# A decoder of two layers: rows sorted by expert during the attention before, and the expert loop rebuilt on plain reads

### Which function is being tuned?

```python
def _L1_attn_ref(src, ...):                        # 16 heads of 64, softmax over the 32 sequences of one position
    q, k, v = split(src @ in_proj_weight.T + in_proj_bias)
    return softmax(q k^T / 8) v @ out_proj_weight.T + out_proj_bias
def _L1_xattn_ref(x1, x2, W, b):
    return x1 @ W1.T + (x2 @ W2.T).sum(1) / 64 + b
def _L1_ffn_ref(x, gamma, beta, router_w, W1, W2):
    res = x
    xn = (x - mu) * rsqrt(var + EPS) * gamma + beta
    logits = xn @ router_w.T
    probs = softmax(logits / TEMP)
    w, idx = top_k(probs, 2)                       # 2 of 8 experts for each token
    wdense = sum(one_hot(idx, 8) * w[..., None], axis=-2)
    h = silu(einsum('btd,edf->betf', xn, W1))      # 128 -> 512
    y = einsum('betf,efd->betd', h, W2)            # 512 -> 128
    return einsum('bte,betd->btd', wdense, y) + res
# x: 32 x 64 x 128, fp32; every stage is followed by a layer norm
x = _layernorm(x + _L0_attn_ref(x, ...))
x = _layernorm(x + _L0_xattn_ref(x, ctx_1024, ctx_1024, ...))
x = _layernorm(x + _L0_ffn_ref(x, ...))
x = _layernorm(x + _L1_attn_ref(x, ...))
x = _layernorm(x + _L1_xattn_ref(x, ctx_1024, ...))
x = _layernorm(x + _L1_ffn_ref(x, ...))
```

### What does the change do?

In the attention pipeline the parts behind the attention run with shorter lags (gate at 3 steps in place of 6, tokens at 3 in place of 5, linear at 2 in place of 3). New parts follow the gate for each tile: the two best experts, their masks, a running count over the tiles, and a matmul that ranks each row within its expert. GpSimd then sends each row twice, with the number of its target beside it, to an area of its expert in DRAM (`sorted`, 135 tiles of 128 rows of 130 numbers), by an indirect DMA to single elements. That tensor is cleared at the start of the kernel by a DMA from a tile of zeros. `last_experts` then computes only which area tile and which expert each of the 39 slots has. SyncE reads the rows of a slot with a plain DMA (ring of 8), and the first weights of the slot's expert with another (ring of 4, 256 KB each), in place of all experts' first weights in SBUF. The first weights are stationary and the rows move, so that the hidden values come out feature-major and the four transposes fall away. The loop is written out in full in place of a hardware loop.

```diff
+AREA_TILES, SPARE_TILES = NT, SLOTS - 2 * NT
+SORTED_TILES = NE * AREA_TILES + SPARE_TILES
+SLOTS_SPARE = 15
...
                 nc.tensor.transpose(ps_b, normed[:, t % 2], c["ident"]).then_inc(back_done, 1)
+            def linear(t):
+                bank_free(t + 2, t + 1, t, t - 1)
+                nc.tensor.matmul(ps_l, xt[:, t % 2], w["x_w1"], start=True, stop=True).then_inc(lin_done, 1)
+            def tokens_t(t):
+                pe.wait_ge(z_ready, 2 * t + 1)
+                bank_free(t + 3, t + 2, t + 2, t)
+                nc.tensor.transpose(ps_z, rows[:, t, 1:1 + P], c["ident"]).then_inc(z_done, 1)
             def project(t):
...
             def gate(t):
-                till(pe, y_ready, t + 6, NT)
-                till(pe, lin_ready, t + 4, NT)
-                till(pe, xnt_ready, t + 2, NT)
-                nc.tensor.matmul(ps_g[:, NE * t:NE * t + NE], xnt[:, t % 2], w["router"], start=True, stop=True).then_inc(gate_done, 1)
-            in_steps(NT, (1, scores), (2, forms(0)), (-3, linear), (0, weighted), (2, forms(1)), (-5, tokens_t), (2, forms(2)), (-2, back),
-                     (1, residual_t), (2, forms(3)), (-6, gate), (0, project))
+                pe.wait_ge(xnt_ready, t + 1)
+                till(pe, u_out[0], 2 * (t + 3) + 2, 2 * NT)
+                till(pe, place_ready, t, NT)
+                nc.tensor.matmul(ps_g, xnt[:, t % 2], w["router"], start=True, stop=True).then_inc(gate_done, 1)
+            def rank(t):
+                if t == 0:
+                    pe.wait_ge(tables_ready, 4)
+                pe.wait_ge(chosen_ready, t + 1)
+                till(pe, before_ready, t, NT)
+                till(pe, u_out[0], 2 * (t + 4) + 1, 2 * NT)
+                till(pe, picked_ready, t, NT)
+                nc.tensor.matmul(ps_k, earlier[:], chosen[:, t % 2], start=True, stop=False)
+                nc.tensor.matmul(ps_k, every[:], before[:, t % 2], start=False, stop=True).then_inc(rank_done, 1)
+                if t == NT - 1:
+                    pe.wait_ge(before_ready, NT)
+                    pe.wait_ge(u_out[1], 2 * NT)
+                    nc.tensor.matmul(ps_n, every[:], before[:, NT % 2], start=True, stop=True).then_inc(c["counted"], 1)
+            in_steps(NT, (2, forms(0)), (1, scores), (-2, back), (2, forms(1)), (0, weighted), (-2, linear), (2, forms(2)),
+                     (1, residual_t), (-3, tokens_t), (-4, rank), (2, forms(3)), (-3, gate), (0, project))
...
-            in_steps(NT, (2, context_sum), (-1, statistics), (1, context_out), (1, softmax), (-3, statistics_lin), (0, weighted_out),
-                     (2, form_out), (1, sums), (1, residual), (-1, scaling), (1, probs_t), (-4, scaling_lin))
+            def choose(t):
+                dve.wait_ge(gate_done, t + 1)
+                nc.vector.max(ranked[:, t, :], ps_g).then_inc(ranked_ready, 1)
+                dve.wait_ge(ranked_ready, t + 1)
+                nc.vector.max_index(place[:, t % 2, :], ranked[:, t, :], ps_g).then_inc(place_ready, 1)
+            def masks(t):
+                dve.wait_ge(place_ready, t + 1)
+                till(dve, mask_ready, 2 * t, 2 * NT)
+                nc.vector.tensor_copy(placef[:], place[:, t % 2, 0:2]).then_inc(mask_ready, 1)
+                dve.wait_ge(mask_ready, 2 * t + 1)
+                till(dve, chosen_ready, t - 1, NT)
+                nc.vector.tensor_tensor(mask[:, t % 2], c["iota"].unsqueeze(1).broadcast_to([P, 2, NE]),
+                                        placef[:].unsqueeze(2).broadcast_to([P, 2, NE]), ALU.is_equal).then_inc(mask_ready, 1)
+            def pick(t):
+                dve.wait_ge(rank_done, t + 1)
+                nc.vector.tensor_tensor(picked[:], mask[:, t % 2], ps_k.unsqueeze(1).broadcast_to([P, 2, NE]), ALU.mult).then_inc(picked_ready, 1)
+                dve.wait_ge(picked_ready, t + 1)
+                nc.vector.reduce_sum(slotf[:], picked[:], axis=AX.X).then_inc(slot_step, 1)
+                dve.wait_ge(slot_step, 2 * t + 1)
+                nc.vector.scalar_tensor_tensor(slot[:, t, :], slotf[:], float(P + 2), c["iota"][:, 0:2], ALU.mult, ALU.add).then_inc(slot_step, 1)
+            in_steps(NT, (-3, rows_out), (-1, statistics), (1, context_out), (1, softmax), (2, form_out), (-2, linear_out), (0, weighted_out),
+                     (-3, last_residual), (-1, scaling), (1, residual), (1, sums), (-2, moments_lin), (-4, pick), (-3, choose), (1, probs_t), (-3, masks))
...
+            def tables(t):
+                if t == 2:
+                    nc.gpsimd.tensor_copy(earlier[:], c["earlier"]).then_inc(tables_ready, 1)
+                    nc.gpsimd.tensor_copy(every[:], c["all"]).then_inc(tables_ready, 1)
+                    nc.gpsimd.tensor_copy(before[:, 0], c["starts"]).then_inc(tables_ready, 1)
+                    nc.gpsimd.tensor_copy(rows[:, :, 0:P + 2:P + 1], c["numbers"]).then_inc(tables_ready, 1)
...
+            def counts(t):
+                if t == 0:
+                    pool.wait_ge(tables_ready, 4)
+                pool.wait_ge(mask_ready, 2 * t + 2)
+                till(pool, rank_done, t, NT)
+                nc.gpsimd.tensor_tensor(chosen[:, t % 2], mask[:, t % 2, 0], mask[:, t % 2, 1], ALU.add).then_inc(chosen_ready, 1)
+                pool.wait_ge(chosen_ready, t + 1)
+                till(pool, before_ready, t, NT)
+                nc.gpsimd.tensor_tensor(before[:, (t + 1) % 2], before[:, t % 2], chosen[:, t % 2], ALU.add).then_inc(before_ready, 1)
+            def scatter(t):
+                if t == 0:
+                    pool.wait_ge(filled[0], filled[1])
+                pool.wait_ge(z_ready, 2 * t + 1)
+                pool.wait_ge(slot_step, 2 * t + 2)
+                for k in range(2):
+                    nc.gpsimd.nop(nofuse=True)
+                    nc.gpsimd.indirect_dma_start(sorted_dram.rearrange("n (d one) -> (n d) one", one=1), bass.IndirectOffsetOnAxis(slot[:, t, k:k + 1], axis=0),
+                                                 rows[:, t, k:k + P + 1], None).then_inc(scattered, 16)
+            in_steps(NT, (-1, keep_residual), (3, tokens), (3, tables), (1, normalise), (-3, counts), (-4, scatter))
...
+        RX, RW, RY = 8, 4, 4
+        xs, xst = sb("xs", [P, RX, P + 2]), sb("xst", [P, 2, P])
+        w1, hid = sb("w1", [P, RW, FF]), sb("hid", [P, 2, NF, P])
+        target, ys = sb("target", [P, SLOTS], U32), sb("ys", [P, RY, P])
...
+            sp.wait_ge(step, AREA)
+            sp.wait_ge(c["scattered"], 16 * 2 * NT)
+            def rows_in(t):
+                if t >= RX:
+                    sp.wait_ge(xst_done, t - RX + 1)
+                    sp.wait_ge(target_ready, t - RX + 1)
+                at = sp.value_load(area[0:1, t:t + 1], min_val=0, max_val=NE * AREA_TILES + SPARE_TILES - 1)
+                src = sorted_dram.rearrange("(a p) d -> a p d", p=P)[bass.ds(at, 1)].rearrange("a p d -> p (a d)")
+                sp.dma_start(xs[:, t % RX, :], src).then_inc(xs_in[t % RX], 16)
+            def weights_in(t):
+                if t >= RW:
+                    sp.wait_ge(hid_done, t - RW + 1)
+                e = sp.value_load(owner[0:1, t:t + 1], min_val=0, max_val=NE - 1)
+                sp.dma_start(w1[:, t % RW, :], w1_dram[bass.ds(e, 1)].rearrange("e p f -> p (e f)")).then_inc(w1_in[t % RW], 16)
+            in_steps(SLOTS, (2, rows_in), (0, weights_in))
...
-                for k in range(2):
-                    src = results[0:2 * B * S, :].rearrange("(k t p) d -> k p t d", k=2, p=P)[k, :, tiles_of, :]
-                    sp.dma_start(taken[:, tiles_of, k, :], src).then_inc(taken_in[g], 16)
+                for half in range(2):
+                    tiles_of = slice(GROUP * g + 2 * half, GROUP * g + 2 * half + 2)
+                    src = results[SLOTS_SPARE * P:, :].rearrange("(t p k) d -> p t (k d)", k=2, p=P)[:, tiles_of, :]
+                    sp.dma_start(taken[:, tiles_of].rearrange("p t k d -> p t (k d)"), src).then_inc(taken_in[g], 16)
             outputs(sp, range(0, NT, 2))
...
-            for n in range(2 * NT):
-                if n % PART == 0:
-                    pe.wait_ge(step, SPLITF + 2 * (n // PART + 1))
-                    pe.wait_ge(in_tile_ready, 2 * (n // PART + 1))
-                last = nc.tensor.matmul(ps_i[:, 0:2 * SLOTS], at_place[:, n, :], takes[:, n].rearrange("p a s -> p (a s)"),
-                                        start=n == 0, stop=n == 2 * NT - 1)
-            last.then_inc(inverted, 1)
...
+            def tokens_t(t):
+                pe.wait_ge(xs_in[t % RX], nth(t, RX))
+                till(pe, xst_ready, t - 1)
+                nc.tensor.transpose(ps_x[t % 2][:, 0:P], xs[:, t % RX, 1:1 + P], c["ident"]).then_inc(xst_done, 1)
...
+            def hidden(t):
+                pe.wait_ge(w1_in[t % RW], nth(t, RW))
                 pe.wait_ge(xst_ready, t + 1)
-                ge(pe, silu_ready, t - 1)
```

(104 more changed lines are left out.)

299 lines of the change are left out of this document (89 added, 210 removed).

### What did one profiled run look like?

How to read it: one execution, slowest core, us unless ns; L and a number is a source line. 1 busy time by engine, 2 the same in 40 slices (tenths; PEclk the granted TensorE clock), 3 DMA queues, 4 the chain that set the end, 5 groups by cost and what they waited for, 6 DMA issues and landing times. The chain is left out here.

```text
span 603.8 us, 16844 instructions
## 1 busy us (share of the span) xinstructions
PE 509.4 (84%) x5647; PEld 381.7 (63%) x5648; DVE 389.0 (64%) x1116; ACT 297.6 (49%) x726; POOL 226.0 (37%) x327
## 2 busy tenths in 40 slices
PE   3899999999879998599999999997612999999900
PEld 2677778788664444477878888885501667777600
DVE  3568888887637888455768687777395244444444
ACT  2679999888635544243445353543300334344304
POOL 2236766645221222211212112111026377777523
PEclk9879999999959999599999999998755699999965
DMA  6600000000026000000000000000100111111152
GB/s 202 271 3 4 4 4 4 4 3 4 3 74 206 1 0 0 1 1 2 1 2 2 18 2 1 20 2 0 36 1 9 27 52 48 52 52 48 39 153 69
DMA packets 17922, 21.51 MB, mean 36 GB/s; under 512 B 2272, under 2 KB 14560, under 8 KB 17472
## 3 DMA queue, kind: packets, MB, share of 16 engines
q1 hardware_dynamic: 14304, 14.99, 7.6%
q0 software_dynamic: 2496, 5.12, 3.1%
q10 hardware_dynamic: 1056, 0.52, 0.3%
HBM read 15.96 MB, written 4.65 MB: 34 GB/s over the span
## 5 line engine op out<-in xcount | busy, mean ns | idle before, releaser
L748 PEld LDWEIGHTS bank<-seq_xg,fold_form 128*128 128x128 f32 x512 | 64.1, 199 | 26.0 <-issue 23.7
L748 PE MATMUL bank<-seq_xg,fold_form 128*128 128x128 f32 x512 | 72.3, 291 | 1.3 <-POOL seq_xg L991 1.2
L795 PE MATMUL bank<-fold_mix,seq_u 128*128 128x128 f32 x512 | 62.2, 281 | 0.0
L795 PEld LDWEIGHTS bank<-fold_mix,seq_u 128*128 128x128 f32 x512 | 60.1, 196 | 0.0
L1156 PEld LDWEIGHTS bank<-last_w,ffn_hidt 128*128 128x128 f32 x312 | 41.7, 195 | 19.0 <-issue 19.0
L1170 ACT ACTIVATE ffn_xst<-bank,late 128x128 f32<-128x128 f32 x39 | 17.8, 457 | 66.4 <-PE bank L1123 66.4
L996 POOL TENSOR_TENSOR seq_probn<-seq_prob,seq_rsum 128x512 f32<-128x512 f32 x16 | 16.8, 1049 | 79.7 <-DVE seq_rsum L855 79.7
L1344 POOL DMA_INDIRECT results<-ffn_ys,ffn_target x39 | 38.6, 989 | 20.5 <-DVE ffn_ys L1297 6.5
L1337 POOL DMA_INDIRECT ffn_xs<-rows,ffn_source x39 | 38.0, 975 | 21.4 <-issue 13.4
L1138 PE MATMUL bank<-last_w,ffn_xst 128*128 x78 | 45.1, 662 | 0.0
L1156 PE MATMUL bank<-last_w,ffn_hidt 128*128 x312 | 42.2, 279 | 0.4 <-issue 0.4
(11 more groups left out here) (238 smaller groups left out, 1134.7 us busy)
## 6 DMA issues: line engine op xcount, KB each, us to landing
last_w<-in_w SPq DMA_DIRECT2D x16, 256.0 KB, 5.0
late<-in_late SPq DMA_DIRECT2D x1, 3459.5 KB, 13.9
ffn_taken<-results SPq DMA_DIRECT2D x8, 256.0 KB, 5.0
xt_a<-in_xt SPq DMA_DIRECT2D x1, 1024.0 KB, 5.4
ct<-in_ct SPq DMA_DIRECT2D x1, 1024.0 KB, 8.8
rows<-xt_b SPq DMA_DIRECT2D x4, 256.0 KB, 2.3
ffn_xs<-rows,ffn_source POOLq DMA_INDIRECT x39, 2.6
results<-ffn_ys,ffn_target POOLq DMA_INDIRECT x39, 2.3
```

The costliest lines, as they stand in the source:

```text
L748: last = nc.tensor.matmul(ps_a[n % 2][:, P * j:P * (j + 1)], w["form"][:, 4 * n + j, :], xg[:, t % 2], start=True, stop=True)
L795: last = nc.tensor.matmul(ps_y, u[:, t % 2, h, :], w["mix"][:, h, :], start=h == 0, stop=h == H1 - 1)
```

### How long did it take before?

| what | value |
| --- | --- |
| time, median of three runs | 599.98 us (598.85 to 603.17) |
| the profiled execution, its own time | 605.63 us |
| its span, mean granted clock | 603.8 us, 0.899 |
| busy: PE, PEld, DVE, ACT, POOL | 509.4, 381.7, 389.0, 297.6, 226.0 us |
| routing in `last_experts` begins (first L1190 of the chain) | 438.01 us |
| PE busy in 435 to 465 us, granted clock | 5.49 of 30 us, 0.50 |
| last rows stored, landing (chain) | 576.64 + 2.35 us |

### What was expected?

The prediction took TensorE to bound the second layer's attention and the last experts, with a serial routing stretch between. It summed 600 - 23 (stretch) - 20 (loop) + 7 (added costs) = 564 us, 8 in 10 between 548 and 582.

### What happened to the run time?

Faster: a run takes 3.4% less time than it did.

The kernel after takes 579.92 us, the median of four runs (577.3 to 580.96), against 599.78 us before on the same chip (598.85 to 603.17): a ratio of 0.966, with a 95% interval of 0.961 to 0.970. It is 20 us faster, 16 us short of the 564 us that were forecast. The profiled execution took 577.3 us.

A forecast was written before the change was run, and what follows sets the result against it.

The forecast's parts named there:

- a saving on TensorE: Expert loop: four transposes gone (0.45 us) and hidden matmul 0.91 us for 1.07; 39 x 0.52 = 20 us less.
- one transfer on GpSimd in place of two: Expert loop: GpSimd issues one indirect transfer a slot, not two; no time was given for it.
- TensorE bounds the loop before, as it is busy for 29.83 of 30 us: Last experts: TensorE binds at 2.57 us a slot, 175 matmuls at 15 per slot; the store's round trip paces it alike.
- A slot then takes 2.05 us, 20 us less in all: Expert loop: a slot is 0.91 + 0.91 + 0.2, about 2.05 us, so 39 x 0.52 = 20 us less.
- the limit that the forecast worried about: Expert loop: 256 KB of weights a slot, four buffers, 5.0 us landing; late weights under stores could hold slots at 2.9 us.
- The new hidden product saves TensorE half a microsecond a slot: Expert loop: transposes of 0.45 us fall away and the 1.07 us hidden matmul becomes eight short ones, 0.91 us.
- The first hidden matmul comes at 445 us in place of 468: Serial stretch between attention and last experts: routing moves into the attention steps, 23 us less.
- made up for by shorter lags: End of attention: last tile's rank, slot and scatter, about 6 us past 438, given back by draining four steps for six.
- The zeros cost 2 us, and writing them is a few us of DMA off the path: Kernel start: clearing the zero tile before the first stage adds about 2 us; writing 9 MB is off the path.
- Tighter waits in the attention cost 3 us: Attention: rank matmuls and tighter waits add some 0.2 us a tile, 3 us.
- 23 + 20 less and 7 more: Whole kernel: 23 us less in the serial stretch, 20 in the loop; added 2 zeros, 3 attention, 2 late weights.

### Why the direction was right and the gain came out at 20 us, not 36

The main cause of the gain lies in who sends the transfers of the expert loop, and in the routing that left the serial stretch. Before, GpSimd paced the loop: two indirect transfers a slot at 0.98 + 0.30 us each, 2.57 us a slot. The kernel before with only the gather replaced by a plain read on SyncE (always the same rows) took 586.65 us against 600.51 beside it, 14 us less, of which 7.4 lie in the slots and 4.2 ahead of them. After the change SyncE paces it, with two issues a slot, 2.26 us: between the first and the last result of a slot 83.6 us in place of 97.4, 13.8 us less. With the old hidden product put back into the new kernel it took 584.74 us, so 15 of the 20 us do not need the new product. From the attention's last product to the first result it takes 37.3 us in place of 52.6, 15.3 us less. Against these two stand about 11 us at the start of the kernel for the zeros, with which the tensor of sorted rows is cleared. With the zeros moved out of the first stage the kernel took 569.05 us in place of 579.92.

That the loop got faster is in part luck. The forecast counted a saving on TensorE, which was not what paced the loop; what did help, one transfer on GpSimd in place of two, it named without giving it any time.

Point by point, by the steps of the forecast:

- **TensorE bounds the loop before, as it is busy for 29.83 of 30 us.** This step failed. With the old product put back into the new loop a slot takes 2.31 us on TensorE, not 2.57, and its busy time is 30.00 of 30 us: it reads as full at either pace, so it does not say how much TensorE needs. GpSimd, in the loop before, had its 0.30 us gap behind nearly every transfer and almost never a longer one. With the reads of rows shared between two queues matmuls and weight loads reached 20.00 and 19.93 of 20 us, at 1.89 us a slot. The Trainium skill (Perfetto Trace Analysis, Identifying the Most-Contended Engine) says that matmul busy time is a poor measure of how close TensorE is to its bound, and names the share of weight loads as one to use instead. These traces agree for the new product, 25.50 of 30 us when SyncE paced and 19.93 of 20 when TensorE did. For the old product, with 512 columns moving, the share must be read with care: it was 21.87 of 30 us when GpSimd paced and only 23.70 when TensorE did.
- **A slot then takes 2.05 us, 20 us less in all.** TensorE's part was right, even a little high: 1.89 us. What set the pace was not in the sum at all. SyncE loads the slot's number from SBUF (0.27 us), computes the address (0.15 us) and issues (0.33 us), and with the gaps between these one transfer takes it 1.13 us. With every second read of rows moved to ScalarE's queue the kernel took 567.87 us, 12 us less; with half the bytes of weights it took 579.47, no less. So neither the 256 KB nor the four buffers were the limit that the forecast worried about, and the weights landed 2.8 us after their issue, not 5.0. The Trainium skill (Perfetto Trace Analysis, DMA Optimizations) says that spreading transfers over the engines that can issue them may help when the issuing engine, and not the data, is what binds. The two runs agree, although the queue that bound did not look busy: 0.33 of 1.13 us. The size of the term, 20 us, came out at 13.8 between first and last result.
- **The new hidden product saves TensorE half a microsecond a slot.** Nearly, 2.31 to 1.89 us, but hardly used: with the old product in the new loop the kernel took 584.74 us, only 4.8 us more, because SyncE's 2.26 us lies just below 2.31.
- **The first hidden matmul comes at 445 us in place of 468.** It came at 457.34, where before it stood at 467.01. This step failed: counted from the attention's last product it is 30.8 us in place of 41.4, 10.6 less and not 23. From there to the first result of a slot another 4.7 us fell away; there the kernel before had three products in a row 3.7 to 4.2 us apart, at a granted clock of 0.55 between 465 and 480 us. The ranking, slots and indirect writes of the last tiles end at 443.6, and were to be made up for by shorter lags. They were not: the last product of the attention starts at 426.5, GpSimd needs 3.3 us for the counts and the two indirect writes of each of the last tiles, and the next block starts only at 446.7. The lists (3.5 us), three row reads ahead of the weights (3.3 us) and the landing of the weights (2.7 us) then come in series. With the lists computed under the last writes and the weights sent second, the first result came 3.5 us sooner, but the kernel gained only 1.7 us, as SyncE's queue started and ended only 2.9 and 1.9 us sooner (39 slots in 85.3 us for 83.6). On top of the shared reads the same edit gained 6.2 us, from 567.87 to 561.63.
- **The zeros cost 2 us, and writing them is a few us of DMA off the path.** This step failed by 9 us. The write took 35.6 us to land, in the middle of the first stage. The first matmul starts at 11.0 us in place of 8.1, of which 1.7 are the clearing on VectorE and 0.8 a later landing of the inputs in this trace. Then, while 8775 KB pass at 415 GB/s, TensorE has pauses of 2.54 and 1.64 us that no semaphore explains, its granted clock is 0.89 between 30 and 45 us where without the zeros it is 1.00, and it is busy for 10.82 of these 15 us in place of 14.89. Six traces with the zeros in this stage all have such a pause there and reach the first experts at 185.9 to 189.3 us; of three without them two reach them at 175.2 and 175.8. The third, of the kernel before, reaches them at 182.3, with a pause of 1.66 us behind the load of its inputs and a granted clock of 0.53 after it, so the zeros are not the only thing that can bring this about. Why TensorE pauses stays open: that its instruction fetches wait behind the zeros would fit, but it is not shown. No run separates the clearing from the write.
- **Tighter waits in the attention cost 3 us.** They cost nothing: 240.6 us against 243.3 between the first experts and the last product, with TensorE still busy in all of a 30 us window. Nor is the 2.7 us a gain of the new waits, as the kernel with the zeros late took 242.9.

In sum the traces give 15.3 + 13.8 us less, 2.7 us less in the attention, and 10.7 us more at the start against a start without zeros: 21 us, where the medians show 20. The forecast had 23 + 20 less and 7 more. Which part of the miss is the largest depends on the cut. Up to the first result of a slot and from there on the stretch fell short by 7.7 us and the loop by 6.2. By the forecast's own mark, the first hidden matmul, the stretch fell short by 12.4 us, and from that matmul to the last result it was 90.1 us in place of 108.6, only 1.5 us short. If they add up, the two repairs together make up for more than the whole miss, 12 us by the shared reads and 11 us by the zeros. No run has both.

### What carries over to other kernels?

Before a loop is called bound by TensorE, look at the engines that issue its transfers: take the distance from one issue to the next on GpSimd and SyncE, times the issues of a slot, and compare it with the slot. A transfer whose address comes from a register costs its queue 1.13 us here, against 0.33 us of visible busy time. Buffers and bytes do not help then, a second queue does. And work put "off the path" at the start, like a bulk write of scratch memory, has to be priced where it lands: in the first stage it cost 11 us, and moved into the next one at most 2.3 us of that came back.

### What did the runs show of the hardware that was not expected?

- SyncE: 1.13 us from one transfer to the next where the address comes from a register, whether 256 KB, 128 KB or 65 KB were moved. Its waits for free buffers came to 3.9 us in the whole loop.
- GpSimd: 0.96 to 0.99 us for an indirect transfer of 128 rows, and 0.30 us of gap ahead of the next even where it waits for nothing.
- During a bulk write at 415 GB/s TensorE had pauses of up to 2.54 us that no wait accounts for. Up to 60 us the largest was 1.1 us in two starts free of it, and 1.66 us in a third.
- In the first stage of the kernel before, such a pause (1.66 us at 24.68) was followed by a granted clock of 0.53 from 24 to 32 us. The same stage with a pause of 1.1 us kept 1.00 and was 6.5 us shorter. The length of the pause alone does not decide it: during the bulk write, in the kernel with the shared reads, two pauses of 1.10 us (before 26.21 and 34.01) came with a granted clock of 0.79 and 0.60 in the windows 24 to 32 and 32 to 40 us.
